# Attention with paired maxima, x added by the storing DMA, layer norm on GpSimd, and repeated score columns

**Profiler page.** One profiled execution on the slowest core, in us unless ns is written; L12 is line 12 of the kernel. 1 busy time (PEld: TensorE's weight loads), 2 busy tenths in 40 slices (PEclk: granted clock), 3 DMA queues, 4 the chain that ended last, 5 costly groups with the idle time before them and its releaser, 6 DMA issues.

```text
span 684.1 us, 15371 instructions
## 1 busy us (share of the span) xinstructions
PE 603.5 (88%) x4862; PEld 369.1 (54%) x4863; DVE 485.6 (71%) x1223; ACT 384.9 (56%) x785; POOL 375.5 (55%) x698
## 2 busy tenths in 40 slices
PE   4799996899999999689899999898999999989962
PEld 2685442789888888453345445354454453544431
DVE  5746644256888888787777788679887886788425
ACT  2574342333333333167686786777967867779731
POOL 4440774188888888712234455635644556356562
PEclk9999999799999999858899899889998997999965
DMA  8897999224122221131122312313323123110212
GB/s 268 278 312 273 303 352 354 87 76 133 62 68 69 63 61 62 47 90 39 53 58 64 98 44 87 102 63 97 86 85 98 45 87 101 65 63 2 93 38 86
DMA packets 60834, 77.19 MB, mean 113 GB/s; under 512 B 9512, under 2 KB 48872, under 8 KB 60776
## 3 DMA queue, kind: packets, MB, share of 16 engines
q1 hardware_dynamic: 57512, 67.51, 31.4%
q0 software_dynamic: 3264, 8.94, 4.1%
HBM read 44.59 MB, written 31.36 MB: 111 GB/s over the span
## 4 chain that ended last, share of the span: by engine, by line
PE 38%; POOL 17%; ACT 13%; issue 10%; DVE 10%; DMA 6%; SPq 4%; POOLq 1%; DVEq 0%; ACTq 0%
PE psum L1050 10%; ACT region L1130 8%; PE psum L999 6%; PE psum L1087 5%; POOL sorted_x L421 4%; POOL factor L686 4%; PE psum L336 3%; POOL ends L696 3%; DVE mx L1186 3%; POOL factor L690 3%; PE psum L1009 3%; DMA XN<-in_x 2%; SPq L963 2%; PE psum L1069 2%; DMA work<-m_rows 2%
## 5 line engine op out<-in xcount | busy, mean ns | idle before, releaser
L1130 ACT ACTIVATE region<-psum,scales 128x512 f32<-128x512 f32 (+1 forms) x384 | 225.2, 616 | 86.0 <-PE psum L1009 77.4
L1186 DVE TENSOR_REDUCE mx<-psum 128x1 f32<-128x512 f32 (+3 forms) x512 | 224.4, 482 | 66.0 <-PE psum L1005 61.0
L1286 POOL TENSOR_SCALAR_AFFINE_SELECT region<-region 128x384 f32<-128x384 f32 x128 | 69.5, 543 | 184.5 <-ACT region L1130 184.5
L999 PE MATMUL psum<-work 48*128 48x512 f16 (+3 forms) x512 | 143.6, 324 | 12.6 <-DVE mx L1186 8.6
L1009 PE MATMUL psum<-work 50*128 50x512 f16 (+3 forms) x512 | 137.7, 322 | 17.9 <-ACT region L1130 16.8
L1050 PE MATMUL psum<-region,v_aug 128*32 128x512 f32 (+3 forms) x1024 | 108.6, 501 | 2.4 <-POOL region L1288 2.4
L1004 PE MATMUL psum<-mask,ident 64*128 64x128 bf16 x512 | 110.3, 233 | 0.0
L999 PEld LDWEIGHTS psum<-work 48*128 48x128 f16 x512 | 44.9, 97 | 107.8 <-DVE mx L1186 76.3
L1005 PE MATMUL psum<-mask,ident 64*128 64x64 bf16 x512 | 97.0, 198 | 0.0
L739 PE MATMUL psum<-region,ends 128*128 x312 | 73.9, 380 | 0.2 <-ACT ends L763 0.2
L768 ACT ACTIVATE ends<-ends 128x256 f32<-128x256 f32 x39 | 16.3, 417 | 99.1 <-POOL ends L698 99.1
(11 more groups left out here) (143 smaller groups left out, 1037.4 us busy)
## 6 DMA issues: line engine op xcount, KB each, us to landing
region<-in_w SPq DMA_DIRECT2D x16, 512.0 KB, 6.7
split_qk<-work SPq DMA_DIRECT2D x32, 256.0 KB, 7.5
work<-split_qk SPq DMA_DIRECT2D x128, 64.0 KB, 2.4
sorted_x<-ends SPq DMA_DIRECT2D x10, 514.0 KB, 5.6
sorted_g<-ends SPq DMA_DIRECT2D x39, 128.0 KB, 1.7
ends<-sorted_x SPq DMA_DIRECT2D x35, 128.5 KB, 2.1
v_all<-work SPq DMA_DIRECT2D x8, 512.0 KB, 5.0
work<-split_qk SPq DMA_DIRECT2D x32, 128.0 KB, 2.5
```

Of the source, the lines that this page charges most:

```text
L999: t_.matmul(psum[:, bank, col:col + n], q[:, i * P:n], k[:, 0:n], start=True, stop=False)
L1130: a.activation(probs[:, slot, c * T:c * T + n], psum[:, EXP_BANK + (FILLS * h + c) % 2, 0:n], ACT.Exp, scale=scales[:, 2:3]).then_inc(exp_ ...
L1186: last = v.tensor_reduce(mx[:, i, h:h + 1], psum[:, MAX_BANK + c, col:col + (i + 1) * P], axis=AX_X, op=ALU.max)
L1286: g_.affine_select(out=three, in_=three, compare_op=ALU.is_ge, fill=0.0, base=0, pattern=[[0, 3], [1, P]], channel_multiplier=-1)
```

**Old kernel.**

| what | value |
| --- | --- |
| median of 3 runs | 679.59 us (678.99 to 681.33) |
| profiled execution | 685.84 us, span 684.1 us |
| PE / PEld busy | 603.5 / 369.1 us |
| DVE / ACT / POOL busy | 485.6 / 384.9 / 375.5 us |
| 400 to 500 us: PE, DVE, ACT, POOL busy | 92.19, 83.52, 78.26, 52.27 us, granted clock 0.95 |

**Computes.**

```python
# x: (8, 512, 256), 16 heads of 16, 8 experts
xn = layernorm(x)
q, k, v = split(xn @ w_qkv)                        # per head
scores = q @ k.T / sqrt(16), causal                # 512 x 512 a head
s = layernorm(softmax(scores) @ v @ w_proj + b_proj + xn) * gamma1 + beta1
y = top-1 expert MLP of xn (8 experts, 256 -> 512 -> 256, gelu), times top_val
g = silu(layernorm(y) * gamma2 + beta2)
out = x + s * g
```

**Modification.** The maxima of the 256-column part of two heads share one bank, and one reduction takes both. The output is first filled with a DMA copy of x, and the store from GpSimd's queue adds to it in memory, in place of a load of x and a sum on VectorE. The step of the layer norm that subtracts the mean and divides is done in one operation on GpSimd (on VectorE in the last sequence), in place of ScalarE. And each scores matmul for the exponentials is preceded by a matmul of its first 192 columns (128 for the last tile), with the same operands and to the same place, which the full one overwrites.

```diff
     MAX_PARTS = (((0, 3),), ((0, 2), (3 * P, 0)), ((0, 1),))
+    FREED = 5
...
+    def freed(b, h, c):
+        pair, odd = divmod(NH * b + h, 2)
+        return FREED * pair + (FREED if c == 2 else 2 * odd + c + 1)
...
     def affine(eng, wait, m, t):
+        if t - LN_STEP in range(TT):
+            i = t - LN_STEP
+            wait(fin_pool, F_ALL * m + F_RSTD)
+            eng.tensor_scalar(x2[:, i, :], x2[:, i, :], fin_mv[:, i, 0:1], fin_r[:, i:i + 1],
+                              ALU.subtract, ALU.mult).then_inc(fin_pool, 1)
...
-                    if t == 5 and prev2:
-                        at_least(sp, fin_dve, D_ALL * (b - 2))
-                        sp.dma_start(x_now[:], x_tiles[b - 2]).then_inc(x_loaded, 16)
-                    if t == 15 and prev2:
-                        sp.wait_ge(fin_dve, D_ALL * (b - 1))
-                        sp.dma_start(out_tiles[b - 2], out_sb[:]).then_inc(out_stored, 16)
+                    if t == 6 and cur:
+                        at_least(sp, x_copied[b % 2], 16 * (b // 2))
+                        sp.dma_start(env["out"][b], env["x"][b]).then_inc(x_copied[b % 2], 16)
...
             def scores_for_exp(b, h, j, bank, col):
                 q, k = stack_of(b, h, M_ROW + 2)
+                n = min(T - j * P, P + HALF)
+                t_.matmul(psum[:, bank, col:col + n], k[:, j * P:(j + 1) * P], q[:, j * P:j * P + n], start=True, stop=True)
                 return t_.matmul(psum[:, bank, col:col + T - j * P], k[:, j * P:(j + 1) * P], q[:, j * P:T],
                                  start=True, stop=True)
...
-                    at_least(pe, max_free, FILLS * (NH * b + h) + c - 2)
+                    if (b, h) != (0, 0) and not (c == 2 and h % 2):
+                        pe.wait_ge(max_free, freed(b, h - 1, c))
+                    if c == 2 and h % 2:
+                        pe.wait_ge(max_ready, FILLS * (NH * b + h))
...
                         col, i = MAX_PARTS[c][n]
+                        if c == 2:
+                            col = 2 * P * (h % 2)
...
-            def layernorm(m, i):
-
-                act.wait_ge(fin_pool, F_ALL * m + F_SHIFT)
-                a.activation(x2[:, i, :], x2[:, i, :], ACT.Identity, bias=fin_shift[:, i:i + 1],
-                             scale=fin_r[:, i:i + 1]).then_inc(fin_act, 1)
...
             def maxima(b, h, c):
+                if c == 2:
+                    if h % 2:
+                        dve.wait_ge(max_ready, FILLS * (NH * b + h) + c + 1)
+                        v.tensor_reduce(mx[:, 1, h - 1:h + 1], psum[:, MAX_BANK + c, :].rearrange("p (a n) -> p a n", a=2),
+                                        axis=AX_X, op=ALU.max).then_inc(max_free, 1)
+                    return
...
-                v.scalar_tensor_tensor(out=gate[:, pair, :], in0=gate[:, pair, :], scalar=0.5, in1=x2[:, pair, :],
+                v.scalar_tensor_tensor(out=out_sb[:, pair, :], in0=gate[:, pair, :], scalar=0.5, in1=x2[:, pair, :],
                                        op0=ALU.mult, op1=ALU.mult).then_inc(fin_dve, 1)
-
-            def add_x(m, half):
...
-                v.tensor_tensor(out_sb[:, pair, :], gate[:, pair, :], x_now[:, pair, :], ALU.add).then_inc(fin_dve, 1)
...
+                if t == STORE_STEP:
+                    wait(fin_dve, D_ALL * (m + 1))
+                    wait(x_copied[m % 2], 16 * (m // 2 + 1))
+                    pool.dma_start(out_tiles[m], out_sb[:], accum_op=ALU.add).then_inc(out_stored, 16)
...
-                    after(F_RSTD, g_.tensor_tensor(fin_r[:], fin_r[:], minus_half[:], ALU.pow))
-                    after(F_MEAN, g_.tensor_scalar(fin_shift[:], fin_mv[:, :, 0], -1.0, None, ALU.mult))
-                    g_.tensor_tensor(fin_shift[:], fin_shift[:], fin_r[:], ALU.mult).then_inc(fin_pool, 1)
+                    g_.tensor_tensor(fin_r[:], fin_r[:], minus_half[:], ALU.pow).then_inc(fin_pool, 1)
```

More of the change, by code:

```diff
@@ L82, in build @@
         v_all = nc.dram_tensor("v_all", [B, P, TT, D], F32).ap()
-        x_tiles = x.rearrange("b (t p) d -> b p t d", p=P)
         x_rows = x.rearrange("b (t p) d -> p (b t) d", p=P)
@@ L830, in attention @@
     MT = env["MT"]
-    split_qk, v_all, v_aug, unit, sorted_g, x_tiles, out_tiles = (
-        env[k] for k in ("split_qk", "v_all", "v_aug", "unit", "sorted_g", "x_tiles", "out_tiles"))
+    split_qk, v_all, v_aug, unit, sorted_g, out_tiles = (
+        env[k] for k in ("split_qk", "v_all", "v_aug", "unit", "sorted_g", "out_tiles"))
     ident_2, mask_2 = env["ident_2"], env["mask_2"]
@@ L852, in attention @@
     o_rec = sb("o_rec", [P, TT, 4])
-    attn, x2, gate, out_sb, x_now, attnT = (env["ends"][:, n * TT * D:(n + 1) * TT * D] for n in range(6))
-    attn, x2, gate, out_sb, x_now = (buffer.rearrange("p (t d) -> p t d", t=TT) for buffer in (attn, x2, gate, out_sb, x_now))
+    attn, x2, gate, out_sb, attnT = (env["ends"][:, n * TT * D:(n + 1) * TT * D] for n in range(5))
+    attn, x2, gate, out_sb = (buffer.rearrange("p (t d) -> p t d", t=TT) for buffer in (attn, x2, gate, out_sb))
     attnT = attnT.rearrange("p (k n) -> p k n", k=KC)
@@ L859, in attention @@
     fin_r = sb("fin_r", [P, TT])
-    fin_shift = sb("fin_shift", [P, TT])
     rows_loaded, ROWS_LOADED = env["rows_loaded"], 16 * 13
@@ L870, in attention @@
     at_ready, at_done, op_ready, op_done = sem("at_ready"), sem("at_done"), sem("op_ready"), sem("op_done")
-    slot_copied, gathered, x_loaded = sem("slot_copied"), sem("gathered"), sem("xf_loaded")
+    slot_copied, gathered = sem("slot_copied"), sem("gathered")
+    x_copied = [sem(f"x_copied_{s}") for s in range(2)]
     out_stored = sem("out_stored")
[L874 to L878, removed]
+    fin_dve, fin_pool = sem("fin_dve"), sem("fin_pool")
+    D_MV, D_ALL = 2 * TT, 2 * TT + 2
+    F_EPS, F_RSTD = range(1, 3)
+    F_NORM, F_GAMMA, F_BETA = (3, 4, 6, 9), (5, 7, 10, 12), (8, 11, 13, 14)
+    F_ALL = F_RSTD + 3 * TT
     def bodies(eng, body):
@@ L895, in attention @@
     ROWS_LAG, EXP_LAG, PV_LAG, SUMS_LAG, TOKENS_LAG = 4, 7, 12, 15, 17
-    FACTOR_STEP, LN_STEP, GAMMA_STEP, BETA_STEP, GATE_STEP, ADD_STEP = 5, 7, 8, 9, 12, 14
+    FACTOR_STEP, LN_STEP, GAMMA_STEP, BETA_STEP, GATE_STEP, STORE_STEP = 5, 7, 8, 9, 12, 15
     PLACE_STEP = 9
@@ L905, in affine @@
     def affine(eng, wait, m, t):
+        if t - LN_STEP in range(TT):
[3 more added lines that the diff above has]
+                              ALU.subtract, ALU.mult).then_inc(fin_pool, 1)
         if t - GAMMA_STEP in range(TT):
             i = t - GAMMA_STEP
-            wait(fin_act, TT * m + i + 1)
+            wait(fin_pool, F_ALL * m + F_NORM[i])
             eng.tensor_tensor(x2[:, i, :], x2[:, i, :], env["g1_row"], ALU.mult).then_inc(fin_pool, 1)
@@ L912, in affine @@
             i = t - BETA_STEP
-            wait(fin_pool, F_ALL * m + F_AFFINE[i][0])
+            wait(fin_pool, F_ALL * m + F_GAMMA[i])
             eng.tensor_tensor(x2[:, i, :], x2[:, i, :], env["be1_row"], ALU.add).then_inc(fin_pool, 1)
@@ L1169, in body @@
                         place_v(b, t - PLACE_STEP)
-                    if prev2 and t - LN_STEP in range(TT):
-                        layernorm(b - 2, t - LN_STEP)
             tokens_scalar(act)
@@ L1190, in split_maxima @@
             def split_maxima(b, g):
-                dve.wait_ge(max_free, FILLS * (NH * b + 4 * g + 4))
+                dve.wait_ge(max_free, freed(b, 4 * g + 3, 2))
                 at_least(dve, mt_ready, 4 * b + g - 1)
@@ L1233, in gated @@
                 dve.wait_ge(gathered, 16 * TT * (m + 1))
-                dve.wait_ge(fin_pool, F_ALL * m + F_AFFINE[2 * half + 1][1])
-                v.scalar_tensor_tensor(out=gate[:, pair, :], in0=gate[:, pair, :], scalar=0.5, in1=x2[:, pair, :],
+                dve.wait_ge(fin_pool, F_ALL * m + F_BETA[2 * half + 1])
+                at_least(dve, out_stored, 16 * m)
+                v.scalar_tensor_tensor(out=out_sb[:, pair, :], in0=gate[:, pair, :], scalar=0.5, in1=x2[:, pair, :],
                                        op0=ALU.mult, op1=ALU.mult).then_inc(fin_dve, 1)
-            def add_x(m, half):
[L1239 to L1242, removed]
-                v.tensor_tensor(out_sb[:, pair, :], gate[:, pair, :], x_now[:, pair, :], ALU.add).then_inc(fin_dve, 1)
             def body(b, cur, prev, nxt, prev2):
@@ L1263, in body @@
                         gated(b - 2, t - GATE_STEP)
-                    if prev2 and t - ADD_STEP in range(2):
-                        add_x(b - 2, t - ADD_STEP)
             tokens_vector(dve)
```

**Predicted.** No engine was taken as full in attention; VectorE's maxima came nearest, with TensorE mostly waiting for them. From 679.6 us: less 11 (VectorE), plus 3 (repeats), plus 1 (store), less 10 (clock), giving 662 us, 8 in 10 between 640 and 684.

**Effect.** Run time went up by 1.8%.

The kernel became slower: 690.2 us in the median (689.21 to 692.05), against 679.29 us for the kernel before beside it (673.67 to 681.33). The ratio is 1.0177, with an interval of 1.0113 to 1.0241. The forecast was 662 us, with 640 to 684 us as its range. The ratios here leave out executions that took over 1.5% longer than the fastest of the same kernel, so a ratio can differ from that of the two medians.

What follows compares the result with a forecast made beforehand.

Steps and rivals of the forecast that it cites:

- The store at the end, charged 1 or 2 us: At the kernel's end, the store that adds in memory may lengthen the end by 1 or 2 us; 1 us was summed.
- The layer norm on GpSimd was said to cost little: Its first step moves from ScalarE to half-busy GpSimd; in the last sequence to VectorE, paid for by the removed sum.
- Half of VectorE's 21 us was credited: In attention, paired maxima save 9.9 us and removed sums 11.2 us; half, 11 us, credited since VectorE also waits for TensorE.
- The repeats were held to be hidden behind the mask: In attention, repeated columns run beside the mask's 192, in the array's empty half; only 3 us charged, for issue.
- the 10 us credited: In attention, repeats may raise the granted clock from a mean of 0.90; 33 us at stake, 10 us credited.
- 0.46, from two windows of 10 us: VectorE's work at granted clocks 0.70 and 1.00, 5.92 and 8.18 us: 2.8 us lost in 6 us at half clock.
- The rival that was named: In attention, repeats delay each exponential without clock gain: 36 us against 11 us saved, 704 us; chance of slower 0.17.

**Why the prediction was wrong.**

The main cause of the loss is the end of the kernel, behind the last maximum, where little is left for late work to hide behind: it grew from 50.9 to 61.5 us, 10.6 us, and the measured loss is 10.9 us (690.2 against 679.29 us, with an interval of some 8 to 16 us). Inside attention a loss and a gain about cancel: at full clock a sequence of 16 heads takes 1.2 us more (44.3 against 43.1), an estimated 8 us over the kernel, and the higher clock gives some 7.5 us back. With the adding store and the layer norm on GpSimd both undone, and all else of the change kept, the kernel took 680.25 us, a ratio of 1.0 (0.9946 to 1.0053) to the kernel before, and the end 50.2 us. Its mean clock was also higher than the changed kernel's (0.954 against 0.943), and by a line of time against mean clock, fitted to 26 executions of the kernel before (4.7 us for each 0.01), the two undone are worth 4.5 us at the same clock, although the end itself, read from the traces, shrinks by 11.3 us. A sequence that takes 0.4 us longer accounts for some 3 us of the gap; the rest is open.

Against the forecast the misses are, as estimates: 11 us credited for VectorE that did not come, 5 us too little for the store, 5 us for the layer norm that was charged nothing, 5 us too little for the repeats (3 charged, some 8 measured) and 2.5 us too much for the clock. That is some 28 us, and 690.2 less 662 is 28.

- **The store at the end, charged 1 or 2 us, cost 6 us.** From the issue of the last adding store on GpSimd to the end of the span it is 9.6 us, where it was 3.5 us from that of the plain store on the sync queue; the sum of 1.3 us on VectorE that it replaces does not pay for that. It lands 6.2 us after its issue where the plain one landed after 2.9 us, and GpSimd's closing drain, which before was over at 680.3 us, ahead of the plain store's issue, now ends 3.1 us behind the landing. With the plain store back alone the kernel took 684.31 us and its end 5.3 us less. A plain store from GpSimd's queue was not tried, so how much the adding costs and how much the issue from GpSimd is not shown. The prediction had the direction and no row for the size: no store of that kind was in the trace before. The Trainium skill, "DMA: Bandwidth & Descriptors", in its section on the anatomy of one DMA, gives an issue from GpSimd some 2.0 us plus the bytes over 436e3 per us; the 512 KB here would be an estimated 3.2 us by that page. The landing took 6.2 us, about twice that, and the measurement decides.

- **The layer norm on GpSimd was said to cost little because GpSimd is about half busy.** That is an average over the span, and it holds inside attention: there the changed kernel with the norm on ScalarE again took 44.6 us a sequence against 44.3, so relieving ScalarE was worth 0.3 us. In the last sequence, where VectorE does it, it cost nothing either, as forecast: from the last mean and variance to the store's issue it is 7.1 us where it was 8.1. But the norm of the sequence before the last runs on GpSimd too, after its last mask, and there GpSimd is the chain. One such operation on 128 x 256 takes 1.21 us there, against 0.60 us on ScalarE and 0.41 us on VectorE, and it runs in line with the gains and biases (0.71 us each). The chain grew from 5.5 to 10.3 us. VectorE waited 5.28 us for it, and the last heads' normalising, which stands behind that wait in VectorE's order, came late: 33.6 us after the last 512-column maximum (660.59 us) where it was 28.4 us (661.64). With the norm on ScalarE again alone the end fell from 61.5 to 56.0 us; the kernel took 687.47 us, only 2.7 us less. The Trainium skill, "GPSIMD Engine Reference", section on engine selection, puts GpSimd about 2x behind VectorE for elementwise work with two inputs; the gains and biases agree (0.71 against 0.42 us), while the subtraction and product with two scalars for each partition is 3x behind.

- **Half of VectorE's 21 us was credited, 11 us, and nothing came.** This is the term furthest out, and both of its steps failed. The 21 us were priced from mean durations, and those of neighbours on VectorE overlap: four maxima with means of 681, 550, 279 and 418 ns, 1.93 us together, take 1.67 us in a row (at 633.25 us). VectorE's busy time in a sequence fell only from 36.85 to 35.94 us, 7 us in eight sequences. And VectorE is not what sets the pace, though TensorE's waits named it. In one sequence before, TensorE's loads of the maxima's scores idled 9.6 us for VectorE's maxima and 2.3 us for "issue"; in the changed kernel 4.7 and 2.5 us for the maxima and 5.1 us for "issue", which is 11.9 against 12.3 us in all. "Issue" is time for which the profile shows no other engine as the cause. The wait changed its name, not its length. Of these 5.1 us, 2.9 stand right behind a product with v (0.62 us at 453.13 us) and 1.3 behind the projection's matmuls, which suggests that TensorE's own order of work was next in line; no run tests that. Taking the sums with x off VectorE won 0.7 us in the last four heads, and the next sequence's first four heads gave back 0.8; with the sums back the sequence took 44.2 us against 44.3. With the paired maxima alone the kernel took 5.0 us more than the kernel before at the same clock (ratio 1.0047, 0.9978 to 1.0116, with the longest executions left out and the clock not). Why they cost, rather than only not gain, was not settled.

- **The repeats were held to be hidden behind the mask, and charged 3 us.** The timeline shows that as right for two of the three fills of a head (a fill is what goes into one PSUM bank) and wrong for the third. A head's last fill runs straight into the first fill of the next head, whose scores lie in the other half of the array. Before, they started in the shadow of the mask, 0.12 us after the fill began. The timeline of the kernel before:

```profile
504.34 0.28 PE L1009 MATMUL psum<-work 50*128 50x256 f16 x1
504.46 0.22 PE L1004 MATMUL psum<-mask,ident 64*128 64x128 bf16 x1
504.46 0.38 PE L999 MATMUL psum<-work 48*128 48x512 f16 x1
504.52 0.19 PE L1005 MATMUL psum<-mask,ident 64*128 64x64 bf16 x1
...
504.86 0.64 PE L1050 MATMUL psum<-region,v_aug 128*32 128x256 f32 x8
...
505.43 0.33 PE L1009 MATMUL psum<-work 50*128 50x384 f16 x1
...
505.81 0.19 PE L1005 MATMUL psum<-mask,ident 64*128 64x64 bf16 x1
```

  The same fills in the changed kernel:

```profile
499.34 0.25 PE L1017 MATMUL psum<-work 50*128 50x192 f16 x1
499.43 0.27 PE L1018 MATMUL psum<-work 50*128 50x256 f16 x1
499.45 0.22 PE L1011 MATMUL psum<-mask,ident 64*128 64x128 bf16 x1
...
499.54 0.38 PE L1006 MATMUL psum<-work 48*128 48x512 f16 x1
...
499.94 0.64 PE L1064 MATMUL psum<-region,v_aug 128*32 128x256 f32 x8
...
500.51 0.25 PE L1017 MATMUL psum<-work 50*128 50x192 f16 x1
...
500.89 0.19 PE L1012 MATMUL psum<-mask,ident 64*128 64x64 bf16 x1
```

  The middle fill takes the same 0.38 us from its first matmul to its last (505.43 to 505.81, 500.51 to 500.89). The last fill and the next head's first take 0.61 us up to the product with v where they took 0.52. That is 192 columns at 2.4 GHz (0.08 us) exposed in each head, 0.09 x 16 = 1.4 us in a sequence; measured with the repeats alone in the kernel before was 1.0 us (44.1 against 43.1), and without them in the changed kernel 0.9 us. The kernel before with the repeats alone took 8.9 us more than without at the same clock. The reading of the timeline is not tested by itself: repeats in two fills only were not tried.

- **The clock came back, for somewhat less than the 10 us credited.** Between 320 and 600 us it went from 0.91 to 1.00, no half-clock stretch left; in the last sequence it fell from 1.00 to 0.89. Its worth is read from two sequences of the kernel before: 46.8 us at 0.89 (10.3 us at half clock) and 43.1 us at 1.00, so 0.36 us for each us at half clock (the prediction had 0.46, from two windows of 10 us), and 50 us of them would be 18 us in that stretch. But the profiled execution of the kernel before had more half-clock stretches than most. By the medians of the mean clock, 0.927 to 0.943 at 4.7 us for each 0.01 is 7.5 us. The repeats' own cost takes it all: alone in the kernel before they gave 682.43 us against 680.45 us. They are not the whole of the clock either, since the changed kernel without them ran at 0.96 in that stretch. The Trainium skill, "TensorE: Matmul & The Clock Gate", section on what is actually happening, says that the clock is set by how busy TensorE has lately been; the runs agree: with more matmul work in the same waits, the repeats alone, the clock between 320 and 600 us was 0.98 where it was 0.91, and the median over the whole span 0.942 where it was 0.927.

- **The rival that was named, repeats exposed in full with no gain in clock at 704 us, did not happen.** By the timeline one repeat in four was exposed, and the clock did rise. The net loss came from the end, to which the prediction had given two sentences.

**What to carry to other kernels.**

An engine's busy share says nothing of its place at the end: list what runs behind the last piece of pipelined work, in order, and price each moved operation there by itself, from the slowest engine's row. A store through a slower path costs its full latency once, at the very end, and the engine that issues it must still finish behind it, so the last one can keep the fast path even where the others change. Price work taken off an engine by its busy time in a stretch, not by the mean durations of its operations, which can overlap. Filler for the clock is free only where its half of the array stands empty up to the next wait; look one fill further than the mask that is to hide it, and time a sequence at full clock with and without it.

**What the hardware showed that was not expected.**

- The adding store of 512 KB from GpSimd's queue takes a median of 6.2 us from issue to landing, against 2.9 us for the plain store from the sync queue (8 each). GpSimd is held for 1.43 us by each.
- GpSimd's closing drain takes 5.9 us in the kernel before (674.4 to 680.3 us), hidden behind VectorE's last work. With the last store issued from GpSimd it ends at 688.3 us, 8.0 us after that issue is over (680.29) and 3.1 us after the store has landed.
- Durations of neighbouring operations on VectorE overlap: four maxima whose means add up to 1.93 us take 1.67 us in a row.
- A subtraction and product with two scalars for each partition on 128 x 256 takes GpSimd 1.21 us, more than a sum of two tensors of that size (0.71 us).
- Matmuls in different halves of the array start out of program order: the next head's 512 columns started at 504.46 us, ahead of the 64-column mask matmul of the head before, at 504.52 us.
